# A six-sublayer decoder kernel: the update and scales of a group one turn later, and token scores and mixing with batches in four column bands

### Which function is being tuned?

```python
# third sublayer: switch layer
probs = softmax(h @ Wg, axis=1); best = argmax(probs, axis=1)
mask = one_hot(best, E); gate = sum(probs * mask, axis=1)
locations = cumsum(mask, axis=0) - 1.0
mask = mask * (locations < cap)          # cap = n // E
... # out[n] = gate[n] * (h[n] @ We + be) where the token found room, else 0

# fourth sublayer: agent attention
agent = einsum('bnc,c->bn', q, w_conv1)
agent_attn = softmax(einsum('bn,bnc->bc', agent * scale, k), axis=-1)
agent_v = softmax(einsum('bc,bnc->bn', agent_attn, v), axis=-1)   # token scores
agent_v = einsum('bn,bnc->bc', agent_v, v)                        # mixing of tokens
agent_tok = softmax(agent[:, :, None], axis=-1)
return agent_tok * agent_v[:, None, :]
```

### Which lines change?

On DVE a turn now routes group t, takes the agent scores of t-2, updates t-1, measures its variance, weighs t, and finishes the scales of t-1; the loop has two turns more. PE turns the tokens of t-2 in turn t, and ACT's order inside a turn moves `read_tokens` and `normalise_tokens` to the end. The token scores and the mixing go to four 32-partition bands of the PSUM bank: batch 4g+r goes to band r, and neighbouring matmuls to different bands; the softmax and the transposes behind them then take 128 rows. The function of `variances` is the first half of the former `scales`.

```diff
 def turn_rows(g):
-                reuse(pe, tokens_t_ready, DC * (g - 2))
+                reuse(pe, tokens_t_ready, DC * (g - 3))
 def turn_tokens(g):
-                pe.wait_ge(turned_read, DC * min(g + 3, GROUPS))
+                pe.wait_ge(turned_read, DC * min(g + 4, GROUPS))
...
-                if in_range(t - 1):
-                    turn_tokens(t - 1)
+                if in_range(t - 2):
+                    turn_tokens(t - 2)
...
-            for b in range(B):
+            for g in range(GROUPS):
                 for c in range(DC):
-                    last = pe.matmul(banks[0:B, 0, 0:S], channel_wide[:, c, b, :], tokens_t[:, c, b // G, b % G * S:(b % G + 1) * S],
-                                     start=b == 0 and c == 0, stop=b == B - 1 and c == DC - 1)
+                    for r in range(G):
+                        last = pe.matmul(banks[B * r:B * (r + 1), 0, 0:S], channel_wide[:, c, G * g + r, :], tokens_t[:, c, g, r * S:(r + 1) * S],
+                                         start=g == 0 and c == 0, stop=g == GROUPS - 1 and c == DC - 1)
...
-            pe.transpose(banks[0:S, 1, 0:B], token_probs[:, :], keep.ident[0:B, 0:B]).then_inc(pe_step, 1)
+            pe.transpose(banks[0:S, 1, 0:4 * B], token_probs[:, :], keep.ident[:, :]).then_inc(pe_step, 1)
...
-            for b in range(B):
-                last = pe.matmul(banks[0:B, 2, 0:D], weights_wide[:, b, :], tokens[:, b, :], start=b == 0, stop=b == B - 1)
+            for g in range(GROUPS):
+                for r in range(G):
+                    b = G * g + r
+                    last = pe.matmul(banks[B * r:B * (r + 1), 2, 0:D], weights_wide[:, B * b:B * (b + 1)], tokens[:, b, :],
+                                     start=g == 0, stop=g == GROUPS - 1)
...
 # ACT, in each turn
-                if in_range(t - 1):
-                    normalise_tokens(t - 1)
                 if in_range(t + 1):
                     read_rows(t + 1)
                 if in_range(t):
                     exponentials(t)
-                if in_range(t - 1):
-                    read_tokens(t - 1)
                 if in_range(t + 2):
                     normalise_rows(t + 2)
+                if in_range(t - 2):
+                    read_tokens(t - 2)
+                if in_range(t - 1):
+                    normalise_tokens(t - 1)
...
 # DVE
-            for t in range(GROUPS):
-                route(t)
-                if t > 0:
-                    agent_scores(t - 1)
-                weigh(t)
-                update(t, 0)
-                update(t, 1)
-                scales(t)
-
-            agent_scores(GROUPS - 1)
+            for t in range(GROUPS + 2):
+                if in_range(t):
+                    route(t)
+                if in_range(t - 2):
+                    agent_scores(t - 2)
+                if in_range(t - 1):
+                    update(t - 1, 0)
+                    update(t - 1, 1)
+                    variances(t - 1)
+                if in_range(t):
+                    weigh(t)
+                if in_range(t - 1):
+                    scales(t - 1)
```

More of the change, by code:

```diff
@@ L1375, in switch_and_agent @@
         token_sum, key_probs_t = (sb(n, [128, DC, B]) for n in ("token_sum", "key_probs_t"))
[L1376 to L1380, removed]
+        key_exp, key_probs, mixed = sb("key_exp", [B, D]), sb("key_probs", [B, D]), sb("mixed", [4 * B, D])
+        channel_wide, weights_wide = sb("channel_wide", [128, DC, B, B]), sb("weights_wide", [S, GROUPS * 4 * (B + 1)])
+        token_exp, token_probs = sb("token_exp", [4 * B, S]), sb("token_probs", [4 * B, S])
+        key_stat, token_stat = sb("key_stat", [B, 4]), sb("token_stat", [4 * B, 4])
+        gathered, agent_v = sb("gathered", [128, DC, 4 * B]), sb("agent_v", [128, D])
         own, own_inverse, own_probs, own_wide = sb("own", [S, B]), sb("own_inverse", [S, B]), sb("own_probs", [S, 4, B]), sb("own_wide", [128, GROUPS, S])
@@ L1502, in _ @@
             for c in range(DC):
-                last = pe.transpose(banks[:, 1, c * B:(c + 1) * B], mixed[:, c * 128:(c + 1) * 128], keep.ident[0:B, 0:B])
+                last = pe.transpose(banks[:, 1, c * 4 * B:(c + 1) * 4 * B], mixed[:, c * 128:(c + 1) * 128], keep.ident[:, :])
             last.then_inc(pe_step, 1)
@@ L1506, in _ @@
             for c in range(DC):
-                last = pe.matmul(banks[:, 3, 0:D], gathered[:, c, :, :].rearrange("p r b -> p (r b)"), wv_t[:, c, :], start=c == 0, stop=c == DC - 1)
+                last = pe.matmul(banks[:, 3, 0:D], gathered[:, c, :], wv_t[:, c, :], start=c == 0, stop=c == DC - 1)
             last.then_inc(pe_step, 1)
@@ L1573, in _ @@
             act.wait_ge(dve_step, 1)
-            act.activation(key_exp[:, :], banks[0:B, 0, 0:D], ACT.Exp, bias=stat[:, 0:1], accum_out=stat[:, 1:2]).then_inc(act_step, 1)
+            act.activation(key_exp[:, :], banks[0:B, 0, 0:D], ACT.Exp, bias=key_stat[:, 0:1], accum_out=key_stat[:, 1:2]).then_inc(act_step, 1)
             act.wait_ge(pe_step, 2)
@@ L1581, in _ @@
             act.wait_ge(dve_step, 3)
-            act.activation(token_exp[:, :], banks[0:B, 0, 0:S], ACT.Exp, bias=stat[:, 4:5], accum_out=stat[:, 5:6]).then_inc(act_step, 1)
+            act.activation(token_exp[:, :], banks[:, 0, 0:S], ACT.Exp, bias=token_stat[:, 0:1], accum_out=token_stat[:, 1:2]).then_inc(act_step, 1)
             act.wait_ge(pe_step, 5)
-            act.activation(weights_wide[:, :, :].rearrange("p b j -> p (b j)")[:, 0:B * B:B + 1], banks[0:S, 1, 0:B], ACT.Copy).then_inc(act_step, 1)
+            act.activation(weights_wide[:, :].rearrange("p (g i) -> p i g", g=GROUPS)[:, 0:G * (B + 1):B + 1, :],
+                           banks[0:S, 1, 0:G * (B + 1)].rearrange("p (r i) -> p r i", r=G)[:, :, 0:B:G], ACT.Copy).then_inc(act_step, 1)
             act.wait_ge(pe_step, 6)
-            act.activation(mixed[:, :], banks[0:B, 2, 0:D], ACT.Copy).then_inc(act_step, 1)
+            act.activation(mixed[:, :], banks[:, 2, 0:D], ACT.Copy).then_inc(act_step, 1)
             act.wait_ge(pe_step, 7)
-            act.activation(gathered[:, :, :, :], banks[:, 1, 0:DC * B].rearrange("p (c b) -> p c b", c=DC).unsqueeze(2).broadcast_to([128, DC, 4, B]),
-                           ACT.Copy).then_inc(act_step, 1)
+            act.activation(gathered[:, :, :], banks[:, 1, 0:DC * 4 * B].rearrange("p (c b) -> p c b", c=DC), ACT.Copy).then_inc(act_step, 1)
             act.wait_ge(pe_step, 8)
@@ L1599, in _ @@
             pool.memset(channel_wide[:, :, :, :], 0.0).then_inc(wide_cleared, 1)
-            pool.memset(weights_wide[:, :, :], 0.0).then_inc(wide_cleared, 1)
+            pool.memset(weights_wide[:, :], 0.0).then_inc(wide_cleared, 1)
             pool.wait_ge(loaded, weights.count)
@@ L1681, in update, with variances @@
                     dve.bn_stats(stats2[:, t, :], keep.x[:, t, :]).then_inc(measured, 1)
-            def scales(g):
+            def variances(g):
                 at, here = SCALING * g, slice(G * g, G * (g + 1))
@@ L1691, in scales @@
                 dve.tensor_scalar(variance2[:, here], moments2[:, here, 1], EPS, None, ALU.add).then_inc(scaling, 1)
+            def scales(g):
+                at, here = SCALING * g, slice(G * g, G * (g + 1))
                 dve.wait_ge(rooted, g + 1)
@@ L1699, in scales, with softmax @@
                 dve.scalar_tensor_tensor(shift2[:, here], moments2[:, here, 0], -1.0, rstd2[:, here], ALU.mult, ALU.mult).then_inc(scales_ready, 1)
[L1701 to L1710, removed]
+            def softmax(source, exps_of, probs, stat, first):
+                dve.wait_ge(pe_step, 1 if first else 4)
+                dve.reduce_max(stat[:, 2:3], source, AX_X).then_inc(small_step, 1)
+                dve.wait_ge(small_step, 1 if first else 3)
+                dve.tensor_scalar(stat[:, 0:1], stat[:, 2:3], -1.0, None, ALU.mult).then_inc(dve_step, 1)
+                dve.wait_ge(act_step, 1 if first else 4)
+                dve.reciprocal(stat[:, 3:4], stat[:, 1:2]).then_inc(small_step, 1)
+                dve.wait_ge(small_step, 2 if first else 4)
+                dve.tensor_scalar(probs, exps_of, stat[:, 3:4], None, ALU.mult).then_inc(dve_step, 1)
             dve.memset(ones[:, :], 1.0).then_inc(constants, 1)
@@ L1718, in _ @@
             dve.wait_ge(loaded, weights.count)
-            for t in range(GROUPS):
-                route(t)
-                if t > 0:
-                    agent_scores(t - 1)
-                weigh(t)
-                update(t, 0)
-                update(t, 1)
-                scales(t)
-            agent_scores(GROUPS - 1)
+            for t in range(GROUPS + 2):
[11 more added lines that the diff above has]
+                    scales(t - 1)
             dve.wait_ge(agent_ready, B)
             dve.tensor_tensor(own[:, :], agents, agents, ALU.subtract).then_inc(own_step, 1)
-            softmax(banks[0:B, 0, 0:D], key_exp[:, :], key_probs[:, :], 0)
```

(3 more changed lines are left out.)

### What did one profiled run look like?

The page is one execution under the profiler, slowest core; times in us unless marked ns, Lnnn a source line. Parts: engine busy times, 40 slices in busy tenths (PEclk is TensorE's granted clock), DMA queues, the critical chain, the costliest instruction groups (busy, mean ns, idle before and its releaser), DMA issues. The chain is left out here.

```text
span 3027.9 us, 60052 instructions
## 1 busy us (share of the span) xinstructions
PE 2686.9 (89%) x20638; PEld 1752.0 (58%) x20639; DVE 2008.4 (66%) x4550; ACT 1517.9 (50%) x2982; POOL 459.2 (15%) x482
## 2 busy tenths in 40 slices
PE   6899999986799999999786689999999799969993
PEld 3344444443476767666665357777777655556662
DVE  2699999897377777777543457777777456653334
ACT  2666666662366666666342146666666233302222
POOL 0000000000200000000042111111110033224441
PEclk9899999997899999999877789999999799969997
DMA  4000000000000000000000100000000210001125
GB/s 113 0 1 0 0 0 0 0 0 20 21 22 20 20 20 15 20 20 11 7 8 1 40 16 21 20 22 23 20 20 11 70 64 19 20 21 63 62 64 165
DMA packets 57928, 80.55 MB, mean 27 GB/s; under 512 B 8880, under 2 KB 47058, under 8 KB 57490
## 3 DMA queue, kind: packets, MB, share of 16 engines
q1 hardware_dynamic: 51778, 62.69, 7.2%
q0 software_dynamic: 6048, 16.52, 1.7%
HBM read 63.59 MB, written 15.60 MB: 26 GB/s over the span
## 5 line engine op out<-in xcount | busy, mean ns | idle before, releaser
L1146 DVE CUSTOM_DVE_ANT_0 xa_h_scores<-xa_h_score_bank,xa_h_added 112x375 f32<-112x375 f32 x1024 | 518.1, 544 | 148.4 <-PE xa_h_score_bank L1081 132.6
L1240 ACT ACTIVATE xa_h_probs<-xa_h_scores,xa_h_negmax 112x375 f32<-112x375 f32 x1024 | 561.4, 600 | 0.9 <-DVE xa_h_negmax L1153 0.6
L1093 PEld LDWEIGHTS xa_h_turn_bank<-keep_ident,xa_h_probs 112*125 112x125 f32 x3072 | 398.6, 190 | 91.2 <-DVE xa_h_probs_t L1160 22.2
L1093 PE MATMUL xa_h_turn_bank<-keep_ident,xa_h_probs 112*125 112x112 f32 x3072 | 438.5, 280 | 8.8 <-DVE xa_h_probs_t L1160 8.5
L1160 DVE COPY xa_h_probs_t<-xa_h_turn_bank 125x448 f32<-125x448 f32 x512 | 319.0, 623 | 150.6 <-PE xa_h_turn_bank L1093 137.5
L1246 ACT ACTIVATE xa_h_probs_t<-xa_h_turn_bank 125x448 f32<-125x448 f32 x256 | 138.6, 541 | 304.0 <-PE xa_h_turn_bank L1093 304.0
L679 DVE TENSOR_TENSOR_SCAN mb_state<-mb_decay,mb_drive 128x1792 f32<-128x1792 f32 x64 | 249.4, 3897 | 0.8 <-ACT mb_decay L613 0.2
L1081 PE MATMUL xa_h_score_bank<-xa_h_keys,xa_h_queries 32*112 32x375 f32 x2048 | 231.8, 522 | 11.2 <-DVE xa_h_row_max L1146 10.6
L474 PE MATMUL mb_y_bank<-mb_read_out,keep_ident 128*128 128x448 f32 x448 | 203.3, 602 | 34.0 <-DVE mb_read_out L695 23.7
L1106 PEld LDWEIGHTS xa_h_sums_bank<-xa_h_probs_t,xa_h_values 125*32 125x32 f32 x6144 | 142.0, 110 | 154.2 <-DVE xa_h_probs_t L1160 149.1
L1106 PE MATMUL xa_h_sums_bank<-xa_h_probs_t,xa_h_values 125*32 125x112 f32 x6144 | 202.7, 265 | 14.4 <-issue 6.0
(11 more groups left out here) (342 smaller groups left out, 4151.3 us busy)
## 6 DMA issues: line engine op xcount, KB each, us to landing
xa_context<-in_ctx_t SPq DMA_DIRECT2D x64, 375.0 KB, 3.1
lm_w<-in_m_w SPq DMA_DIRECT2D x16, 512.0 KB, 9.9
lm_e_wide<-lm_result_rows SPq DMA_DIRECT2D x8, 896.0 KB, 9.5
keep_x<-in_x SPq DMA_DIRECT2D x4, 896.0 KB, 15.8
lm_latent_rows<-lm_rows SPq DMA_DIRECT2D x8, 448.0 KB, 3.2
out_x<-keep_x SPq DMA_DIRECT2D x8, 448.0 KB, 6.0
xa_mask_raw<-in_key_mask SPq DMA_DIRECT2D x1, 1312.5 KB
mb_f_pw<-in_pw SPq DMA_DIRECT2D x1, 1024.0 KB
```

Of the source, the lines that this page charges most:

```text
L1093: last = pe.transpose(turn_bank[(par + kc) % 2][0:KP, g * S:(g + 1) * S], probs[par][:, g, kc * KP:(kc + 1) * KP], keep.ident[0:S, 0:S])
L1146: dve.tensor_tensor_reduce(scores[par][:, g, :], score_bank[g][0:S, 0:SK], added[s][:, :], 1.0, -BIG, ALU.add, ALU.max, row_max[par][:, g: ...
L1240: act.activation(probs[par][:, g, :], scores[par][:, g, :], ACT.Exp, bias=negmax[s][:, G * c + g:G * c + g + 1]).then_inc(probs_ready, 1)
```

### How long did it take before?

| what | value |
|---|---|
| median time of the runs | 3015.07 us |
| the profiled execution's own time | 3029.68 us |
| its span | 3027.9 us |
| PE / DVE / ACT / POOL busy, whole span | 89% / 66% / 50% / 15% |
| the function's loop (first logits read to last agent score) | 1519.7 to 1634.0 us |
| token scores, PE | 1644.4 to 1658.6 us |
| mixing, PE | 1660.6 to 1676.3 us |
| final additions | 1679.2 to about 1700 us |
| PE busy, granted clock in 1519 to 1533 us | 14.00 of 14 us, 0.78 |
| the same in 1533 to 1547 us | 7.96 of 14 us, 0.71 |
| the same in 1575 to 1589 us | 10.83 of 14 us, 0.87 |
| the same in 1603 to 1617 us | 9.88 of 14 us, 0.98 |
| the same in 1644.4 to 1658.6 us | 14.18 of 14.2 us, 0.87 |

### Faster or slower?

Faster: a run takes 1.0% less time than it did.

The changed kernel took 2995.68 us (median of 4 runs, 2984.83 to 3002.05); the kernel before, 3022.0 us in 4 runs (3014.1 to 3029.4). The ratio is 0.990, with a 95% interval of 0.987 to 0.9929. Applied to the 3015.07 us from which the forecast started, that is 2985 us, against 2980 us forecast. A later series of both kernels gave 0.9881 (0.9863 to 0.9899).

The account below looks back on a forecast made before the run. The loop was taken as bound by DVE, its new 10.0 us turn closed by the logits chain and nearly filled by PE's work. Sum: 3015 - 15 (loop) - 20 (bands) = 2980 us, range 2964 to 2994.

Parts of the forecast that it names:

- 3.5 us a turn for GpSimd's bias: In the loop, DVE's wait between weigh and update, 28.1 / 8 = 3.5 us a turn, would go with update a turn later.
- The loop's 15 us: Gain in the loop: of seven intervals between turns, five at 3 us and two, at low clock, at none.
- filling and emptying of the pipeline: At the loop's start and end, the effects of filling and emptying should cancel; no net gain or loss counted.
- The steady turn: In the loop, one turn: 13.4 - 3.5 - 1.1 - 0.8 + 1.65 + 0.4 = 10.0 us.
- 1.1 us for its power: In the loop, DVE's wait for POOL's power, 9.1 / 8 = 1.1 us a turn, would go, the power running under weigh.
- The chain from weights to logits to routing: In the loop, logits of t+1 wait for weigh(t), nearly last in DVE's turn, so their 1.65 us no longer hide.
- TensorE's own work: In the loop, PE's work of about 9.5 us a turn at full clock nearly fills the 10.0 us turn.
- The clock: Strongest way to slower: loop at lower clock, PE 19 us a turn, 39 us more, 3034 us; slower by over 0.5%: 0.03.
- The bands: Behind the loop, token scores and mixing in bands gain 10 and 11 us, less about 1 us: 20 us.
- The prices from the earlier banded products: From an earlier sublayer's 0.033 us per matmul at 112 columns: scores 4.2 us, mixing 4.8 us.
- about 1 us: Behind the loop, taken off the bands' gain for wider transposes and a low clock at the start.

Follow-up runs that it names:

- early logits: Changed kernel, but the gate logits of t+1 wait only until DVE has read those of t, with the places in another PSUM bank: 0.9888 (0.9862 to 0.9914).
- reordered last turns: Changed kernel with bias on TensorE, early logits, and the last group's update before the previous group's agent scores in the last but one turn: 0.9877.

### Why was the prediction right in its sum, and where its terms were off?

**The main cause.** The change took 33.0 us out of this function: 114.3 to 99.4 us in the loop, 45.9 to 27.8 us behind it (35.6 us in a second profile, with 98.9 and 25.8 us). In both profiles an unchanged later stage gave back about 6 us. The kernel's time fell by 1.0%, in a later series by 1.2%. Behind the loop the four bands shortened the token scores from 14.20 to 5.24 us and the mixing from 15.69 to 5.35 us. In the loop DVE no longer waits 3.5 us a turn for GpSimd's bias, but 2.3 us of that came back as longer DVE steps. With the column bands of token scores and mixing alone it fell by 18.6 us, with the new turn order alone by 15.8 us.

**The loop's 15 us came out as 14.9, by other terms.** The forecast was five turns at 3 us gained, two at none because of TensorE's clock, and a filling and emptying of the pipeline that cancel. Measured between the routings of neighbouring groups, the first two steps gained most, 17.1 + 13.4 - 9.9 - 8.8 = 11.7 us, since they hold no agent scores and the first holds no update. The five steady ones gained 67.4 - 57.5 = 9.9 us. From the last routing to the last agent score it took 23.1 instead of 16.3 us: 6.8 us lost, because a group's update and scales still follow after the last routing. Unrounded, the three make 14.9. The steady turns gave 5 us less than forecast, the start and the end of the loop 5 us more. That the two errors cancelled was luck.

**The steady turn: 10.0 us forecast, 11.5 measured.** The waits did go as forecast: the 3.5 us a turn for GpSimd's bias are gone, and of the 1.1 us for its power 0.5 are left. What the sum missed is that the bias now runs while DVE works on the scales, the routing and the agent scores. A DVE step there that reads two operands from SBUF and starts under one of GpSimd's bias operations (0.61 and 0.73 us) is held until that operation ends. A step of four elements took 0.50 to 0.58 instead of 0.16 us, the scan 0.74 instead of 0.24. DVE's busy time per turn rose from 7.9 to 10.2 us, and 13.4 - 3.5 - 0.6 + 2.3 = 11.6 us is close to the turn as measured. With GpSimd's bias left out, the steps fell back to the old durations and the turn to 9.6 to 10.7 us; with the bias moved to TensorE, DVE's busy time was 30.39 / 4 = 7.6 us a turn; so this is shown. The Trainium skill, in "SBUF — State Buffer", section "Who interferes with whom", says that a DVE instruction with two SBUF inputs contends with a GpSimd instruction that reads SBUF, and one with at most one SBUF input, outside the 2-port modes, doesn't. The trace agrees for the bias: the update, whose second large operand lies in PSUM, took 0.45 to 0.48 us under GpSimd's bias operations and 0.46 to 0.48 with the bias left out. It shows no such hold by the power: the product of gate and mask, four elements with both inputs in SBUF, took 0.16 us under that operation of 1.02 us in seven of seven turns, as alone.

**The chain from weights to logits to routing.** The forecast let it close the turn, at 1.65 us. It exists, but the stretched steps of the scales covered it: with the logits' wait loosened the turn stayed at 11.49 us. Only without GpSimd's bias does DVE wait for the logits in each turn, 1.4 us. Which bound remains then is shown with the bias on TensorE: with or without the early logits the turn is 9.65 us, TensorE busy for 38.60 of 38.60 us at full clock. With the bias left out altogether no run loosened the logits, so there it stays open; TensorE was busy for 48.18 of 51 us, at a granted clock of 0.83. The forecast put TensorE's own work at about 9.5 us a turn at full clock. Of the 9.65 us about 1.0 us is the bias products, so by this estimate the work without them is about 8.7 us.

**The clock.** The forecast feared it in the loop. In the changed kernel it didn't set the turn: with 0.78 granted in one stretch and 1.00 in the next (1551 to 1573) the steps were 11.45 and 11.50 us. It mattered behind the loop. TensorE was busy for only 4.91 of the 17.1 us before the last agent score, and the granted clock was 0.65 there and 0.66 behind. With products in those waits whose result nobody reads it was 1.00 and 0.92, and the stretch fell to 22.3 us, from 27.8 us in the first profile of the changed kernel and 25.8 us in the second. The whole kernel didn't gain from it (2995.91 us, the changed kernel beside it 2990.37), as by their profiles the stages ahead of the function and behind it came out longer.

**The bands: 20 us forecast, 18.1 and 20.1 measured.** The prices from the earlier banded products were close: with the bands alone the scores took 4.44 and the mixing 3.66 us (4.2 and 4.8 forecast), and the stretch gained 20.5 us. In the whole change they took 5.24 and 5.35 us in the first profile and 4.83 and 3.66 us in the second; the mixing had a granted clock of 0.68 and 1.00. So the "about 1 us" that the forecast took off for a low clock and wider transposes was enough in one execution and too small by 2 us in the other. The Trainium skill's "TensorEngine Tiling (Array Packing)", section "Theoretical Speedup", gives up to 4 times for a dimension of 32 or less; with the bands alone it was 14.20 / 4.44 = 3.2 times for the scores, at a granted clock of 0.72 against 0.87 before, and 15.69 / 3.66 = 4.3 times for the mixing, at 1.00 against 0.89. Scaled by these clocks both are 3.8 to 3.9, so the trace agrees. The bands came together with the order that gives neighbouring products to different bands; no run has one without the other.

**What the forecast couldn't hold.** The 5.8 us in the later stage come with 9 more packets of instruction loads, one stop of 4.3 us and 6.8 us of half clock behind it; programs of nearly the same length have it or don't. What decides it stays open.

### What carries over to other kernels?

Before work of one engine is moved beside another's, list what runs at the same time afterwards: a wait that disappears can come back as longer instructions, and the busy time per turn tells it (7.9 to 10.2 us here), not the waits. In this kernel DVE's small steps with two SBUF operands were better off without GpSimd's bias operations beside them: with the bias on TensorE, early logits, reordered last turns and products without use that keep the clock up, the function took 109.1 us, 15.5 us less than the changed kernel's second profile, and the kernel 16.8 us less. Profile the same program twice before a difference of 2 us is given a cause. When a loop is made deeper, count its filling and emptying apart (11.7 us won, 6.8 us lost), and look at the clock of what follows an emptying pipeline.

### What did the runs show of the hardware?

- A four-element DVE operation with two inputs in SBUF that started under one of GpSimd's bias operations (256 elements, 0.61 or 0.73 us) ended 0.02 us after it, up to 0.42 us later than alone. Under GpSimd's power of four elements (1.02 us) such an operation took 0.16 us, as alone.
- Thirty-two batches in four column bands cost 0.035 us for each of 128 float32 products of 112 columns (4.44 us, granted clock 0.72), and 0.057 us for each of 64 of 256 columns (3.66 us, at 1.00).
- With TensorE busy for 38.6 of 38.6 us the granted clock was 1.00; with 11.0 of 11.0 us busy in the changed kernel's loop (1551 to 1562) it was 0.78. In the last turns of the loop, with TensorE busy for 4.91 of 17.1 us, it was 0.65; with products without use, 14.40 of 17.1 us busy, it was 1.00.
- A stop of 3.6 to 4.6 us in a stage that no edit touched came and went with 71 against 62 or 63 packets of instruction loads. Behind it the granted clock was 0.50 to 0.53 for 3.4 to 10.2 us.
